# A language-model tower block: folded projection weights and a reordered front

## The edit

The kernel multiplies weights on the chip before the data needs them. It centres W2 (with b2 and the scale) over its 192 columns, multiplies W_dt by W_dtp, sets W_bc beside the product and multiplies both by the centred W2 into one matrix `wf` of 65 by 224. The projections then come straight from the hidden activations, and VectorE scales them in PSUM by each token's reciprocal deviation and adds b_dt. C is transposed afterwards for its way through memory. The means of the activation scales come from partial sums that two matmuls with ones add up. GpSimd masks batch 1's running sums, weighs batch 0's delta and scales part of the weights; ScalarE raises and rounds weights between loop tiles, and VectorE clips them there. Orders of steps, loads and idle matmuls change.

```diff
-            load(wx_lo[:, 0:2 * N], W_bc[0:P, :], k_attn)
-            load(wx_hi[:, 0:2 * N], W_bc[P:D, :], k_attn)
-            load(wx_lo[:, 2 * N:2 * N + R], W_dt[0:P, :], k_attn)
-            load(wx_hi[:, 2 * N:2 * N + R], W_dt[P:D, :], k_attn)
-            sp.wait_ge(k_blank, WDTP_BLANK)
-            load(wdtp[2 * N:2 * N + R, :], W_dtp, k_attn)
-            load(wdtp[XR:XR + 1, :], b_dt, k_attn)
+            load(wdtT, W_dtT, k_fold)
+            load(wdtp, W_dtp, k_fold)
+            load(wcat_lo[:, D:XW], W_bc[0:P, :], k_fold)
+            load(wcat_hi[:, D:XW], W_bc[P:D, :], k_fold)
+            load(b_dt_row[:, :], b_dt[0:1, :].broadcast_to([P, D]), k_attn)
             load(abias[:, :, :], A_log_pairs, k_attn)
+            load(aa1_part[:, :], alpha_a1, k_ffn_load)
+            load(aa2_part[:, :], alpha_a2, k_ffn_load)
+            load(up_bias[:, :], ffn_b1, k_ffn_load)
             sp.wait_ge(gathered[LAST], 16 * JB)
             load(wraw_lo[:, :], ffn_w1T[0:P, :], k_up_load)
             load(wraw_hi[:, :], ffn_w1T[P:D, :], k_up_load)
+            load(rms_row[:, :], rms_scale[0:1, :].broadcast_to([P, D]), k_attn)
             load(d_row[:, :], D_param[0:1, :].broadcast_to([P, D]), k_attn)
-            load(rms_row[:, :], rms_scale[0:1, :].broadcast_to([P, D]), k_attn)
+            load(down_bias[:, :], ffn_b2[0:1, :].broadcast_to([P, D]), k_bias_load)
...
+                    ("act", -5): (("copy_c", 1),),
+                    ("dve", 1): (("normalize_h0", 1),),
+                    ("dve", 3): (("sum_bc", 0), ("sum_bc", 1)),
+                    ("act", 19): (("raise_weight", 0),),
+                    ("act", 21): (("raise_weight", 1),),
+                    ("act", 24): (("raise_weight", 2),),
+                    ("act", 30): (("round_weight", 0),),
+                    ("act", 32): (("round_weight", 1),),
+                    ("act", 38): (("round_weight", 2),),
+                    ("dve", 25): (("clip_weight", 0),),
+                    ("dve", 27): (("clip_weight", 1),),
+                    ("dve", 33): (("clip_weight", 2),),
...
+            running(LAST)
+            rstd_of_features(LAST)
+            rstd_of_h0(0)
+            scale_weight(1)
+            weigh_soft(0)
+            rstd_of_h0(LAST)
+            pool.wait_ge(delta_done, 3)
+            scale_weight(2)
...
+            def copy_fold(_):
+                act.wait_ge(fold_mm, 1)
+                nc.scalar.copy(wcat_lo[:, 0:D], v_ps[:, 1, 0:D])
+                nc.scalar.copy(wcat_hi[:, 0:D], v_ps[0:DH, 1, D:2 * D])
+                nc.scalar.copy(w2cT_lo, v_ps[:, 0, P:P + H + 1])
+                nc.scalar.copy(w2cT_hi, v_ps[0:DH, 0, 2 * P:2 * P + H + 1]).then_inc(k_folded, 1)
+
+            def copy_wf(_):
+                act.wait_ge(wf_mm, 1)
+                nc.scalar.copy(wf[:, :], v_ps[0:H + 1, 0, 0:XW]).then_inc(wf_done, 1)
...
-            for step, b in ((copy_variables, 0), (copy_variables, 1), (rstd_of_features, 0), (copy_alpha, 0),
-                            (load_gelu, 0), (copy_xhatT, 0), (hidden, 0), (copy_h0, 0), (copy_xT, 0), (copy_xhatT, 1),
-                            (copy_dtbc, 0), (hidden, 1), (load_logarithms, 0), (softplus, 0), (softplus_log, 0), (copy_h0, 1),
-                            (sum_squares, 0), (rms_of_delta, 0), (clamp_exp, 0), (copy_xT, 1), (clamp_log, 0), (copy_dtbc, 1),
-                            (square_root, 0), (softplus, 1), (softplus_log, 1), (load_gelu, 0), (copy_first_lndT, 0)):
+            for step, b in ((copy_variables, 0), (copy_variables, 1), (copy_fold, 0), (rstd_of_features, 0), (copy_alpha, 0),
+                            (load_gelu, 0), (copy_xhatT, 0), (copy_wf, 0), (hidden, 0), (copy_h0, 0), (copy_xhatT, 1),
+                            (hidden, 1), (load_logarithms, 0), (softplus, 0), (softplus_log, 0), (sum_squares, 0), (rms_of_delta, 0),
+                            (copy_c, 0), (clamp_exp, 0), (clamp_log, 0), (copy_h0_last, 0), (first_root, 0), (copy_h0_last, 1),
+                            (first_root, 1), (softplus, 1), (softplus_log, 1), (load_gelu, 0), (copy_first_lndT, 0)):
...
+            def raise_weight(part):
+
+                raw = (wraw_lo[:, :], wraw_hi[:, :], w2raw[:, :, :])[part]
+                act.wait_ge(k_prep if part else k_scaled, max(part, 1))
+                nc.scalar.activation(raw, raw, ACT.Relu, bias=-QN).then_inc(k_raised, 1)
+
+            def round_weight(part):
+                raw = (wraw_lo[:, :], wraw_hi[:, :], w2raw[:, :, :])[part]
+                act.wait_ge(k_clipped, part + 1)
+                nc.scalar.activation((wq1_lo[:, :], wq1_hi[0:DH, :], wq2[:, :, :])[part], raw, ACT.Copy,
+                                     bias=QN - MAGIC).then_inc(k_ffn, 1)
...
+            def centre_weights(_):
+
+                dve.wait_ge(k_centred, 1)
+                nc.vector.bn_stats(stat_w[:, :], w2_sb[:, :]).then_inc(k_centred, 1)
+                dve.wait_ge(k_centred, 2)
+                nc.vector.bn_aggr(mv_w[:, :], stat_w[:, :]).then_inc(k_centred, 1)
+                dve.wait_ge(k_centred, 3)
+                nc.vector.tensor_scalar(w2c[:, :], w2_sb[:, :], mv_w[:, 0:1], None, ALU.subtract).then_inc(k_centred, 1)
...
+            def delta_input(b):
+
+                dve.wait_ge(k_attn, 16 * ATTN_LOADS)
+                dve.wait_ge(rstd2_done, 2 * (b + 1))
+                for a in range(2):
+                    dve.wait_ge(pre_mm, 2 * b + a + 1)
+                    for j in range(2):
+                        rows = pre[b][:, a, j * XW:j * XW + D]
+                        last = nc.vector.scalar_tensor_tensor(rows, rows, rstd2[b][:, 2 * a + j:2 * a + j + 1], b_dt_row[:, :],
+                                                              ALU.mult, ALU.add)
+                    last.then_inc(pre_done, 1)
+
+            def scale_bc(b):
+
+                for a in range(2):
+                    part = slice(2 * a, 2 * a + 2)
+                    after(dve, soft_log, 4 * b + a + 1)
+                    last = nc.vector.tensor_tensor(bc[b][:, part, :], pre[b][:, a, 0:2 * XW].rearrange("p (j f) -> p j f", j=2)[:, :, D:XW],
+                                                   rstd2[b][:, part].unsqueeze(2).broadcast_to([P, 2, 2 * N]), ALU.mult)
+                last.then_inc(bc_done, 1)
...
+            def sum_alpha_a(_):
+
+                dve.wait_ge(k_ffn_load, 16 * FFN_LOADS)
+                nc.vector.reduce_sum(aa_sum[0:DH, 0:1], aa1_part[:, :], axis=AXX)
+                nc.vector.reduce_sum(aa_sum[:, 1:2], aa2_part[:, :], axis=AXX).then_inc(k_summed, 1)
+
+            def mean_alpha_a(_):
+
+                dve.wait_ge(fold_mm, 1)
+                dve.wait_ge(k_folded, 1)
+                nc.vector.tensor_scalar(a1[:, :], v_ps[:, 0, 1:2], 1.0 / D, None, ALU.mult)
+                link(nc.vector.tensor_scalar(a2[:, :], v_ps[:, 0, 2:3], 1.0 / FF, None, ALU.mult))
...
-            for step, b in ((pick_variables, 0), (pick_variables, 1), (running, 0), (invert_alpha_w1, 0), (fold_weights, 0),
-                            (features, 0), (statistics_of_features, 0), (fold_bias, 0), (normalize_features, 0),
-                            (running, 1), (invert_alpha_w2, 0), (features, 1), (statistics_h0, 0), (statistics_of_features, 1),
-                            (scale_weight, 0), (normalize_h0, 0), (clip_weight, 0), (normalize_features, 1), (round_weight, 0),
-                            (copy_xT_hi, 0), (scale_weight, 1), (clip_weight, 1), (round_weight, 1), (scale_weight, 2),
-                            (scale_abias, 0), (ffn_scales, 0), (statistics_h0, 1), (softplus, 0), (weigh_soft, 0), (normalize_h0, 1),
-                            (delta, 0), (sum_bc, 0), (copy_xT_hi, 1), (clip_weight, 2), (log_delta, 0), (round_weight, 2),
-                            (scaled_input, 0), (first_w, 0), (copy_first_lndT, 0)):
+
+                raw = (wraw_lo[:, :], wraw_hi[:, :], w2raw[:, :, :])[part]
+                dve.wait_ge(k_raised, part + 1)
+                nc.vector.tensor_scalar(raw, raw, QW, MAGIC, ALU.min, ALU.add).then_inc(k_clipped, 1)
+
+            for step, b in ((pick_variables, 0), (pick_variables, 1), (mask_specials, 0), (mask_specials, 1), (running, 0),
+                            (invert_alpha_w1, 0), (fold_weights, 0), (centre_weights, 0), (sum_alpha_a, 0), (invert_alpha_w2, 0),
+                            (features, 0), (statistics_of_features, 0), (fold_bias, 0), (mean_alpha_a, 0),
+                            (normalize_features, 0), (features, 1), (statistics_of_features, 1), (scale_abias, 0), (ffn_scales, 0),
+                            (normalize_features, 1), (statistics_h0, 0), (scale_first_weight, 0),
+                            (delta_input, 0), (normalize_h0_first, (0, 1, 2)), (softplus, 0), (scale_bc, 0),
+                            (statistics_h0_last, 0), (statistics_h0_last, 1), (delta, 0), (normalize_h0_first, (3,)),
```

(157 more changed lines are left out.)

197 lines of the change are left out of this document (83 added, 114 removed).

## What the kernel has to compute

```python
# 1. token tower: 37 features per token -> h (192 wide)
x = layernorm(feat) * ln_gamma + ln_beta
h = scale * (gelu(x @ W1 + b1) @ W2 + b2)
# 2. selective state space, 16 states per channel, on u = layernorm(h)
B_sel, C_sel = split(u @ W_bc)
delta = softplus(u @ W_dt @ W_dtp + b_dt)            # ranks 192 -> 48 -> 192
delta = soft_clamp(delta * rsqrt(mean(delta**2) + 1e-6) * rms_scale)
half = 0.5 * delta[..., None] * A
A_bar = (1 + half) / (1 - half)
B_bar = sqrt(delta)[..., None] * B_sel / (1 - half)
all_h = scan(A_bar, B_bar * 0.5 * (u + u_prev))       # along the tokens
h = h + sum(C_sel * all_h, states) + D_param * u
# 3. quantized FFN; each weight is round(clip(w / alpha_w, -8, 7))
h = h + ffn(layernorm(h), w1, w2, alpha_w1, alpha_w2, mean(alpha_a1), mean(alpha_a2))
```

## The kernel as it stood

| quantity | before |
|---|---|
| time, median of three runs | 165.41 us |
| time of the profiled execution | 164.46 us |
| span of its slowest core (core 3) | 162.7 us |
| spans of the eight cores | 158.9 to 162.7 us |
| busy: TensorE, VectorE, ScalarE, GpSimd | 140.4, 135.0, 108.7, 99.1 us |
| instructions | 2882 |

### Profiler output for the unedited kernel

The page is one execution under the profiler, slowest core; times in us unless marked ns, Lnnn a source line. Parts: engine busy times, 40 slices in busy tenths (PEclk is TensorE's granted clock), DMA queues, the critical chain, the costliest instruction groups (busy, mean ns, idle before and its releaser), DMA issues.

```text
span 162.7 us, 2882 instructions; the slowest of 8 cores (158.9 to 162.7 us)
## 1 busy us (share of the span) xinstructions
PE 140.4 (86%) x1003; PEld 117.1 (72%) x1003; DVE 135.0 (83%) x274; ACT 108.7 (67%) x220; POOL 99.1 (61%) x96
## 2 busy tenths in 40 slices
PE   7699789399989987798999999679949999988591
PEld 3368658237747856797999999579938989975370
DVE  6732839996999699998998998998897699997892
ACT  3011532118877997999999999997661576975940
POOL 5774001600200899999999999998999834084000
PEclk9959999959999999999999999978999999999959
DMA  0642673000820000133202120222030000000302
GB/s 3 138 57 17 188 190 102 0 0 11 188 71 8 2 0 2 23 76 90 62 17 64 64 69 13 87 69 92 4 67 0 0 4 2 0 0 0 101 0 97
DMA packets 8019, 8.05 MB, mean 49 GB/s; under 512 B 2802, under 2 KB 5348, under 8 KB 8004
## 3 DMA queue, kind: packets, MB, share of 16 engines
q1 hardware_dynamic: 7460, 7.82, 18.5%
q0 software_dynamic: 256, 0.03, 0.7%
q10 hardware_dynamic: 288, 0.01, 0.1%
HBM read 7.00 MB, written 0.85 MB: 48 GB/s over the span
## 4 chain that ended last, share of the span: by engine, by line
PE 45%; DVE 24%; ACT 15%; POOL 8%; issue 6%; DVEq 0%; ACTq 0%; POOLq 0%
PE banks L1508 15%; PE banks L1530 10%; POOL w L390 6%; ACT w L828 3%; PE banks L1368 2%; ACT abar L819 2%; PE banks L1349 2%; POOL rstd L557 2%; PE banks L1358 2%; PE banks L1538 2%; DVE e L1211 2%; PE banks L1595 2%; ACT L693 1%; DVE xq_raw L1300 1%; DVE lnd L1228 1%
## 5 line engine op out<-in xcount | busy, mean ns | idle before, releaser
L1508 PE MATMUL banks<-bidiag,w 128*128 128x129 f32 (+1 forms) x384 | 52.0, 282 | 5.5 <-DVE e L1211 3.7
L1508 PEld LDWEIGHTS banks<-bidiag,w 128*128 128x128 f32 x384 | 47.9, 196 | 8.5 <-DVE e L1211 3.6
L612 POOL TENSOR_TENSOR e<-e,c_wide 128x512 f32<-128x512 f32 x32 | 40.1, 1270 | 5.1 <-DVE e L1211 5.1
L1211 DVE TENSOR_TENSOR_SCAN e<-banks,abar 128x512 f32<-128x512 f32 x32 | 38.7, 1210 | 5.3 <-PE banks L1508 3.7
L390 POOL TENSOR_TENSOR w<-s,bc 128x768 f32<-128x768 f32 x18 | 27.4, 1531 | 10.2 <-DVE w L384 10.1
L1530 PE MATMUL banks<-ident,e 128*128 128x128 f32 x192 | 27.7, 276 | 2.5 <-DVE lnd L1231 2.5
L1530 PEld LDWEIGHTS banks<-ident,e 128*128 128x128 f32 x192 | 22.7, 143 | 2.8 <-DVE lnd L1231 2.6
L1211 DVE TENSOR_TENSOR_SCAN banks<-banks,abar 128x512 f32<-128x512 f32 x16 | 19.4, 1214 | 1.8 <-PE banks L1508 1.5
L828 ACT ACTIVATE w<-s,bc 128x192 f32<-128x192 f32 x48 | 17.8, 443 | 0.9 <-PE banks L1508 0.9
L555 POOL TENSOR_SCALAR rstd<-mv 128x4 f32<-128x4 f32 x4 | 0.8, 194 | 24.6 <-DVE mv L974 13.6
L819 ACT ACTIVATE abar<-xT_lo,abias 128x512 f32<-128x512 f32 x16 | 11.4, 712 | 0.1
(11 more groups left out here) (227 smaller groups left out, 261.9 us busy)
## 6 DMA issues: line engine op xcount, KB each, us to landing
c_wide<-c_rows SPq DMA_DIRECT2D x32, 128.0 KB, 3.5
out_h<-xn SPq DMA_DIRECT2D x4, 192.0 KB, 2.1
w2raw<-in_ffn_w2T SPq DMA_DIRECT2D x1, 576.0 KB, 9.5
e<-in_var_ids SPq DMA_DIRECT2D x2, 256.0 KB
wraw_lo<-in_ffn_w1T SPq DMA_DIRECT2D x1, 384.0 KB, 4.2
aa_row<-in_alpha_a SPq DMA_DIRECT2D x1, 384.0 KB, 8.0
wraw_hi<-in_ffn_w1T SPq DMA_DIRECT2D x1, 192.0 KB, 4.5
feat<-in_tok_table,tok_sb POOLq DMA_INDIRECT x8
```

The source lines that it names most:

```text
L612: pool.tensor_tensor(e[:, tile % ER, :], e[:, tile % ER, :], c_wide[:, group % CR, :], ALU.mult).then_inc(weighed_by_pool, 1)
L1211: nc.vector.tensor_tensor_scan(e[:, tile % ER, :] if r < TG - 1 else v_bank(tile), v_bank(tile), abar[:, tile % AR, :], 0.0, ALU.add, ALU. ...
L1508: last = nc.tensor.matmul(v_bank(tile)[:, j * P:j * P + cols], w[:, group % WR, j, r].rearrange("p a d -> p (a d)"), bidiag[:, 0:cols], st ...
```

## Expected

Bound by a serial front until the first scan, then by four nearly full engines sharing the loop. Terms -9 (front) +2 (delay) -3 (moved work) +2 (loop) save 8 us from 165.4: 157.5 us, range 154 to 162.

## Timing with the edit

Run time went up by 1.6%.

The changed kernel takes 167.29 us against 165.47 us (median of 20 runs each): a ratio of 1.0156, 95% interval 1.0122 to 1.0190. It is slower by 1.6%, where 157.5 us was forecast, about 5% faster. Some executions of any kernel are slower, at a lower granted clock; medians here are over all of them and ratios over the others alone, so a ratio is not the quotient of two medians.

The account below looks back on a forecast made before the run.

Parts of the forecast that it names:

- the front is a serial chain, shortened by the folded weights: Before the first scan: one piece at a time passes between engines; embedding to exponential takes 4.5 us instead of 13.3, saving 9.
- 1.65 us for a reciprocal root: In the front: the GpSimd root that stays between embedding and exponential, 1.65 us of the remaining 4.5 us.
- 2 us of delay ahead of batch 0's features: In the front: reciprocal of down scales (1.34 us) and the late-loaded activation scales' sum now come first, costing 2 us.
- 3 us back from copies, clips and a table load moved away ahead of the first decay tile: Between the logarithm and the first decay tile: moving this work out gives back about 3 us.
- Decay tiles near 45 us: At the loop's start: decay tiles, which began at 55.25 us, should begin near 45.
- 2 us given back by the loop: In the loop, with four engines nearly full: the added ScalarE and VectorE work is charged at 2 us.
- VectorE takes 2 us more: In the loop: VectorE gets 2 us of additional work, within the loop's 2 us charge.
- 5 us of ScalarE passes, absorbed by slack from 110 us on: In the loop's fullest ScalarE stretch: six weight passes, estimated 5 us, with slack from 110 us on (5.41 of 8.00 busy).
- The slower case: Whole kernel: features 5 us late, front at half clock, crowded loop; 168 us, slower by over 1% given chance 0.04.

## Review

### Why the prediction was wrong

The main cause of the slower time: one VectorE clip of 128 by 768, set between loop tiles, was held back for some 7 us behind GpSimd's gapless work. Alone, between the scans of tiles 25 and 26, it turned a lead of 5.1 us over the kernel before into a lag of 2.1 us. With the three loop clips in the form that also writes row sums (its output lacks the rounding constant), and their place and data waits unchanged, the clip took 0.93 us instead of 7.54 and the kernel went from 167.29 us (1.6% slower than before) to 162.37 us (1.8% faster). With nothing but one plain pass of this kind added to the kernel before, the time was 171.80 us against 164.73; with the same pass in the summing form, 165.11 against 164.94.

The stall explains why the change is slower, but not all of the miss: with the clip's 7 us gone the kernel took 162.37 us, still just outside the range of 154 to 162 and 5 us above the forecast.

- **That the front is a serial chain, shortened by the folded weights: right in kind, its terms less so.** The forecast was 9 us saved between the embedding and the exponential of the step input, and 8.0 were measured on core 3 (13.3 to 5.3 us; 12.7 to 5.3 as medians of the eight cores). The forecast counted 1.65 us for a reciprocal root that is the one of batch 1's features; the one of batch 0's embedding took 1.05 us before and 1.01 after. What is left of the stretch is 5.3 us, where 4.5 were forecast.
- **2 us of delay ahead of batch 0's features: smaller.** As a median of the eight cores they start 1.0 us later (16.08 instead of 15.08). On core 3 they start 1.4 us later (16.51 instead of 15.15), but its embedding leaves PSUM at 26.36 us instead of 26.39, so nothing of that was left. On core 5 they start 3.2 us later (18.13 instead of 14.92); it waits longest for the loads behind the activation scales and then has the longest span, 165.0 us.
- **3 us back from copies, clips and a table load moved away ahead of the first decay tile: 1.3 us** (from the start of the exponential to the first decay tile 14.2 us instead of 15.5).
- **Decay tiles near 45 us: nearly right, in part by luck.** They start at 45.83 us on core 3, 9.4 us earlier where 10 were forecast, as a delay that was not there made up for two savings that were too large. Over the eight cores the first scan starts 8.5 us earlier.
- **2 us given back by the loop, with "VectorE takes 2 us more" in it: this is the step that failed.** The loop gave back 9.3 us up to tile 47. The forecast took each pass at its length in the front. There a clip needed 0.55 us and four normalizing passes 1.24, with GpSimd nearly idle. In the loop, where the kernel before already showed GpSimd 8.00 of 8.00 us busy, they took 7.56 and 3.58 us. The step should have asked what these passes share with GpSimd. The trace of before had a hint, though of one GpSimd instruction and not of 7 us: the clip of `xq_raw`, 128 by 768 too, took 1.69 us on core 3 and 0.56 on core 6.
- **5 us of ScalarE passes, absorbed by slack from 110 us on: not absorbed, and hidden by the stall.** The six passes took 5.6 us. In the kernel before, VectorE waited 0.76 us for ScalarE near 116 us. With the summing clips this wait was 2.2 to 2.8 us on the eight cores, and with all clips in the front 3.4 to 4.4; there TensorE, mostly idle meanwhile, fell to half clock behind it (1.2 GHz, granted 0.50), and the kernel took 165.68 us. No run took the passes away alone.
- **The 2 us were too few even without the stall.** With the summing clips the lead shrinks from 8.4 us at scan 0 to 2.9 at scan 47. 3.4 us of that are lost before tile 25. With batch 1's normalization moved ahead of the loop as well, the time was 164.04 us and no better: VectorE then waited 0.74 us for TensorE, busy with batch 1's work, and 1.28 us for a decay tile of ScalarE. What would give these 3.4 us back stays open.
- **The slower case was put at 168 us, near the measured 167.29 by luck.** It rested on loads 5 us late, half clock in the front and a crowded loop. The features came at most 3.2 us late, and on core 3 the front was granted the full clock up to 32 us; core 5, the slowest, was granted 0.57 from 16 to 24 us, after TensorE had been busy 6.63 of 8.00 us at full clock. The crowded loop gave back the lead mostly by one instruction.

On what is shared: the Trainium skill, page "SBUF — State Buffer", section "Who interferes with whom", says that a plain `tensor_scalar` can enter a mode that uses the port pair VectorE shares with GpSimd, that the pair is locked for a whole instruction, and that the form which also writes out its accumulator doesn't enter it. The runs agree with what follows from it: 7.54 and 9.92 us plain, 0.93 us summing; the ports themselves stand in no trace. The summary of the same page of the Trainium skill lets the second to issue block until the first finishes. Here the measurement decides: at 89.05 us GpSimd was in the first of two products of 1.27 us, and the clip came through only after that and five more GpSimd instructions, when GpSimd had run dry at 96.20 us. In all three kernels with a long clip, on all eight cores, the clip ended 0.41 to 0.42 us after the last instruction of GpSimd's gapless run.

### What to carry to other kernels

A VectorE tensor-scalar pass from SBUF to SBUF must not be priced at its length beside an idle GpSimd when it is moved beside a busy one: look in the trace for one form at both places, and count with a bound between one GpSimd instruction (1.69 us for such a clip) and GpSimd's whole gapless run (6 to 10 us here). Where such a pass has to stand in the loop, try a form that doesn't need what GpSimd holds (here 0.93 us instead of 7.54, though the weights then lacked the rounding constant, which would have to be added elsewhere), or a place where GpSimd waits. And after a stall is taken away, look at what it had hidden before its whole length is booked as gain: of about 7 us, 5 came back with the summing clips and 1.6 with all clips in the front.

### What was not expected of the hardware

- Starvation: the waiting engine is passed over again and again, and gets neither a share nor the next turn. The held clip let six GpSimd instructions pass (89.05 to 96.20 us), and in the kernel before with the added pass it lasted 9.92 us. A 64 by 768 clip was held for 6.26 us. Yet the four normalizing passes beside GpSimd's first input tiles took 368 to 1527 ns each, so at most about one GpSimd instruction each, and the clip of `xq_raw` on core 3 of the kernel before was let in after one (1.69 us). What decides between one turn and many was not tried and stays open.
- The stall ends itself: VectorE's scans feed GpSimd, so GpSimd runs dry and the clip passes (GpSimd was idle for 2.81 us in all).
- The next clip, two scans behind the stalled one, took 0.53 us. The profile books the wait as busy time of the clip itself (7539 ns, idle before it 0.0). So such a stall shows in how far the durations of one form are apart, and not in idle time.
